# A recommender block on one core: GpSimd's totals group by group, their squares on ScalarE

## What was changed

GpSimd makes `fm_rest` and `fm_total` for each group by itself, still behind all its gathers, and no longer squares. ScalarE squares and sums the totals of all eight groups: those of group g - 2 in turn g of its loop, groups 4 and 5 behind the loop, groups 6 and 7 at the end as before; VectorE's sum of squares is gone. VectorE makes the scaled one-hot ahead of `fm_take` and the plain one-hot behind the next group's low parts and projection sum. ScalarE's bias copy for tile 6 (`seed(6)`) goes from the end of turn 1 to turn 2, behind the inputs there, and behind the loop `fm_scale` of group 6 goes ahead of `seed(15)`.

```diff
@@ GpSimd
             for g in range(GROUPS):
                 pool.wait_ge(user_in[g], 16 * TILES_PER_GROUP)
-            pool.wait_ge(fm_taken, GROUPS - 2)
-            add_rest(slice(0, TAIL), 1)
-            nc.gpsimd.tensor_tensor(out=fm_total[:, 0:TAIL, :], in0=fm_sum[:, 0:TAIL, :],
-                                    in1=fm_rest[:, 0:TAIL, :], op=ALU.add).then_inc(totals_ready, 1)
-            pool.wait_ge(totals_ready, 1)
-            nc.gpsimd.tensor_tensor(out=fm_sq[:, 0:TAIL, :], in0=fm_total[:, 0:TAIL, :],
-                                    in1=fm_total[:, 0:TAIL, :], op=ALU.mult).then_inc(squares_ready, 1)
-            for g in range(GROUPS - 2, GROUPS):
                 pool.wait_ge(fm_face_done, g + 1)
-                add_rest(tiles(g), g - (GROUPS - 2) + 2)
+                nc.gpsimd.tensor_tensor(out=fm_rest[:, tiles(g), :], in0=fm_small[:, tiles(g), SMALL:SMALL + EMB],
+                                        in1=user_rows[:, tiles(g), :], op=ALU.add).then_inc(users_added, 1)
+                pool.wait_ge(users_added, g + 1)
                 pool.wait_ge(fm_taken, g + 1)
                 nc.gpsimd.tensor_tensor(out=fm_total[:, tiles(g), :], in0=fm_sum[:, tiles(g), :],
                                         in1=fm_rest[:, tiles(g), :], op=ALU.add).then_inc(totals_ready, 1)
@@ ScalarE
             def total_norms(g):
 
-                act.wait_ge(totals_ready, g - (GROUPS - 2) + 2)
+                act.wait_ge(totals_ready, g + 1)
                 for t in range(g * TILES_PER_GROUP, (g + 1) * TILES_PER_GROUP):
-                    last = nc.scalar.activation(total_out[:, t - TAIL, :], fm_total[:, t, :], ACT.Square,
+                    last = nc.scalar.activation(total_out[:, t, :], fm_total[:, t, :], ACT.Square,
                                                 accum_out=sum_sq[:, t:t + 1])
                 last.then_inc(sum_sq_done, 1)
...
                 else:
+                    if g == 2:
+                        seed(6)
                     seed(2 * g + 3)
                     fm_scale(g, parity)
+                    total_norms(g - 2)
                     seed(2 * g + 4)
                 hidden_hi(g + 1, 1 - parity, 0)
...
                 if g == 1:
                     fm_scale(1, 1)
                     seed(5)
-                    seed(6)
                 user_norms(g)
 
             inputs_hi(GROUPS - 1, 1)
+            fm_scale(GROUPS - 2, 0)
             seed(TILES - 1)
-            fm_scale(GROUPS - 2, 0)
             seed(TILES)
+            total_norms(GROUPS - 4)
+            total_norms(GROUPS - 3)
             user_norms(GROUPS - 2)
@@ VectorE
                 else:
                     output_dots(2 * g)
                     visual_lo(g + 2, parity)
+                    merge_scale(g + 2, parity)
+                    scaled_hot(g + 2, parity)
                     fm_take(g, parity)
-                    make_hots(g + 2, parity)
                 hidden_lo(g + 1, 1 - parity, 0)
                 hidden_lo(g + 1, 1 - parity, 1)
                 sum_projection(g + 2)
+                if g > 1:
+                    plain_hot(g + 2, parity)
...
             fm_take(GROUPS - 2, 0)
-            dve.wait_ge(squares_ready, 1)
-            link(nc.vector.reduce_sum(sum_sq[:, 0:TAIL], fm_sq[:, 0:TAIL, :], axis=AX))
             output_dots(TILES - 4)
...
-            dve.wait_ge(sum_sq_done, 2)
+            dve.wait_ge(sum_sq_done, GROUPS)
```

More of the change, by code:

```diff
@@ L26 @@
 FM_COLS = TAB_COLS + REST_COLS
-TAIL = TILES - 2 * TILES_PER_GROUP
 ALONE = TILES - 2
@@ L45, in rec_program @@
     ACT = mybir.ActivationFunctionType
-    AX = mybir.AxisListType.X
     ctx = ExitStack()
@@ L123, in rec_program @@
         fm_total = sb("fm_total", [P, TILES, EMB])
-        fm_sq = sb("fm_sq", [P, TILES, EMB])
         norm_out = sb("norm_out", [P, TILES, EMB])
-        total_out = sb("total_out", [P, TILES - TAIL, EMB])
+        total_out = sb("total_out", [P, TILES, EMB])
         sum_sq = sb("sum_sq", [P, TILES])
@@ L219, in rec_program @@
         totals_ready = sem("totals_ready")
-        squares_ready = sem("squares_ready")
         sum_sq_done = sem("sum_sq_done")
@@ L308, in gather_users @@
                     ).then_inc(user_in[t // TILES_PER_GROUP], 16)
[L310 to L314, removed]
             nc.gpsimd.memset(fold_bias[:], 0.0).then_inc(bias_zeroed, 1)
```

## The computation

```python
face = scale * tanh(stack([gender_emb[gender], attr_emb[attribute], age_emb[age]]))
embeddings = concatenate([user_emb[user_id], hour_emb[hour], face])        # (2048, 5, 64)
so = square(embeddings.sum(axis=1)) - square(embeddings).sum(axis=1)
fm = fm_w[:, cols].sum(axis=2).T + fm_b + 0.5 * so.sum(axis=1)[:, None]
x = concatenate([embeddings.reshape(2048, 320), visual @ visu_w.T + visu_b])
x = relu(x @ w1.T + b1)          # 512
x = relu(x @ w2.T + b2)          # 512
return softmax(fm + x @ w3.T + b3, axis=1)
```

## Where the time went without the edit

| | before |
|---|---|
| median of 3 runs | 90.05 us (89.67 to 90.08) |
| profiled execution: time, span | 89.76 us, 87.5 us |
| TensorE busy | 80.7 us, 92% of the span |
| VectorE busy | 60.4 us, 69% |
| ScalarE busy | 49.4 us, 56% |
| GpSimd busy | 40.2 us, 46% |
| chain that ended last, by engine | PE 67%, DVE 24%, ACT 4% |
| granted TensorE clock, mean | 1.0 |
| layer 2 of one tile in the chain, 59.87 to 62.68 us | 2.8 us |

### Profiler output for the unedited kernel

One profiled execution on the slowest core, in us unless ns is written; L12 is line 12 of the kernel. 1 busy time (PEld: TensorE's weight loads), 2 busy tenths in 40 slices (PEclk: granted clock), 3 DMA queues, 4 the chain that ended last, 5 costly groups with the idle time before them and its releaser, 6 DMA issues.

```text
span 87.5 us, 1382 instructions
## 1 busy us (share of the span) xinstructions
PE 80.7 (92%) x451; PEld 66.4 (76%) x451; DVE 60.4 (69%) x152; ACT 49.4 (56%) x150; POOL 40.2 (46%) x48
## 2 busy tenths in 40 slices
PE   4999989999999999699999999999999898999930
PEld 1356668779789878598799878978898668888920
DVE  1715979995799997795549554955399958185751
ACT  1717659678875845983747464756475071970210
POOL 3476000878777777877787730000059804131210
PEclk9999999999999999999999999999999999999999
DMA  0999998999999998831111010000000000000000
GB/s 5 272 299 215 321 224 293 407 399 355 223 222 143 60 31 26 24 14 1 1 8 1 1 1 0 0 0 0 7 0 0 0 0 0 0 0 0 0 0 8
DMA packets 5351, 7.79 MB, mean 89 GB/s; under 512 B 1633, under 2 KB 2145, under 8 KB 5346
## 3 DMA queue, kind: packets, MB, share of 16 engines
q1 hardware_dynamic: 4320, 7.18, 23.7%
q0 software_dynamic: 1024, 0.54, 17.8%
q10 hardware_dynamic: 2, 0.00, 0.0%
HBM read 7.71 MB, written 0.02 MB: 88 GB/s over the span
## 4 chain that ended last, share of the span: by engine, by line
PE 67%; DVE 24%; ACT 4%; issue 3%; ACTq 0%; DVEq 0%
PE ps_l L838 9%; PE ps_l L840 8%; PE ps_l L841 8%; PE ps_l L885 6%; DVE dot_sink L607 4%; DVE h_lo L583 4%; DVE hot_scaled L555 3%; PE ps_h L793 3%; DVE hot L550 3%; PE ps_h L794 3%; PE ps_h L800 3%; PE ps_h L801 3%; PE ps_h L804 3%; PE ps_xa L776 2%; PE ps_l L858 2%
## 5 line engine op out<-in xcount | busy, mean ns | idle before, releaser
L305 POOL DMA_INDIRECT user_rows<-user_emb,emb_idx x16 | 16.2, 1013 | 13.5 <-DMA w_raw<-w 7.1
L838 PE MATMUL ps_l<-w_hi,h_hi 128*128 128x512 f32 x52 | 21.2, 407 | 0.3 <-DVE h_lo L583 0.3
L840 PE MATMUL ps_l<-w_lo,h_hi 128*128 128x512 f32 x52 | 20.5, 395 | 0.0
L841 PE MATMUL ps_l<-w_hi,h_lo 128*128 128x512 f32 x52 | 20.5, 394 | 0.0
L323 POOL DMA_INDIRECT fm_rows<-fm_user,fm_idx x16 | 15.2, 949 | 4.9 <-issue 4.9
L607 DVE SCALAR_TENSOR_TENSOR dot_sink<-ps_l,w_diff 128x512 f32<-128x512 f32 x13 | 8.9, 688 | 10.6 <-PE ps_l L841 10.6
L433 ACT ACTIVATE ps_l<-out_b 128x512 f32<-128x512 f32 x15 | 9.0, 598 | 5.3 <-DVE dot_sink L607 5.3
L841 PEld LDWEIGHTS ps_l<-w_hi,h_lo 128*128 128x128 f32 x52 | 9.8, 188 | 2.4
L312 POOL TENSOR_TENSOR fm_rest<-fm_small,user_rows 128x128 f32<-128x128 f32 (+1 forms) x3 | 2.8, 946 | 18.9 <-DVE fm_sum L597 13.4
L838 PEld LDWEIGHTS ps_l<-w_hi,h_hi 128*128 128x128 f32 x52 | 9.8, 188 | 2.2 <-issue 0.4
L840 PEld LDWEIGHTS ps_l<-w_lo,h_hi 128*128 128x128 f32 x52 | 9.8, 188 | 1.7
(11 more groups left out here) (149 smaller groups left out, 168.2 us busy)
## 6 DMA issues: line engine op xcount, KB each, us to landing
vis_in<-visual SPq DMA_DIRECT2D x8, 256.0 KB, 7.7
lookup_in<-lookup_inputs SPq DMA_DIRECT2D x8, 256.0 KB, 8.5
w_raw<-w SPq DMA_DIRECT2D x4, 256.0 KB, 6.7
out_b<-out_rows SPq DMA_DIRECT2D x1, 768.0 KB, 8.5
fold_w_sb<-fold_w SPq DMA_DIRECT2D x1, 512.0 KB, 3.6
user_rows<-user_emb,emb_idx POOLq DMA_INDIRECT x16, 8.9
w_raw<-hidden_w SPq DMA_DIRECT2D x1, 256.0 KB, 4.3
fm_rows<-fm_user,fm_idx POOLq DMA_INDIRECT x16, 3.4
```

The lines of the kernel that those rows point to most:

```text
L305: nc.gpsimd.indirect_dma_start(out=user_rows[:, t, :], out_offset=None, in_=user_emb, in_offset=bass.IndirectOffsetOnAxis(ap=emb_idx[:, t: ...
L838: nc.tensor.matmul(o, hi, r(w2_hi[:, k, :]), start=(k == 0 and tile < ADDED_TILES), stop=False, skip_group_check=True)
L840: nc.tensor.matmul(o, hi, r(w2_lo[:, k, :]), start=False, stop=False, skip_group_check=True)
L841: last = nc.tensor.matmul(o, r(h_lo[:, parity, k, tc]), r(w2_hi[:, k, :]), start=False, stop=(k == KT - 1), skip_group_check=True)
```

## Expected

The prediction took TensorE to bound the kernel, busy for 92% of the span, with VectorE and ScalarE feeding it. Its terms summed as 90.05 + 13.4 - 0.6 + 2.0 = 104.9 us, range 102.3 to 107.2 us.

## On the chip

Run time went up by 15.0%.

The change makes the kernel 15% slower: 103.63 us (median of 6, 102.33 to 105.49) beside 89.94 us in the same series, a ratio of 1.150 with a 95% interval of 1.141 to 1.160. The profiled execution took 103.86 us, its span is 102.0 us against 87.5.

A forecast was written before the change was run, and what follows sets the result against it.

The forecast's parts named there:

- ScalarE reaches the squares long before the total exists: Loop turn g = 2: ScalarE would wait some 15 us for group 0's total, made at about 52.1 us behind GpSimd's gathers.
- 2 of the 15 us are slack, TensorE loses 13.4: Turn 2: layer 1 of group 3 evicted at 53.2 us, not 37.77; about 2 of 15.4 us slack, TensorE loses 13.4.
- gains ahead of the stall vanish in it: Before ScalarE's wait in turn 2: any time the change saves there would not shorten the kernel; counted as nothing.
- way to the other side: Strongest opposing case: first totals there by 37 us, ScalarE never stands, short waits fall away, about 88.8 us; faster 0.02.
- minus 0.6 us behind the stall: Last groups: TensorE's waits on VectorE of 0.28 and 0.34 us should go, as long GpSimd additions are gone; minus 0.6 us.
- 2 us for the clock: After TensorE's rest of 13 us: a layer-2 tile of 2.8 us would take twice that at the lower clock; estimated 2 us.
- The sum: Whole kernel: 90.05 + 13.4 - 0.6 + 2.0 = 104.9 us; slower 0.97.

## Afterwards

### Why the prediction was right

It forecast 104.9 us (102.3 to 107.2), and 103.63 us was measured.

**The main cause.** ScalarE comes to the squares of group 0's totals at 36 us, in turn g = 2 of its loop over the groups. GpSimd makes that total only behind all of its gathers, at 51.9 us. ScalarE takes its instructions in order, so for 15.8 us neither the bias copy nor the eviction of the next group's layer 1 nor the copy that TensorE's transposes need gets its turn, and TensorE stands still for 13.45 us. With that one wait put into the old kernel and no work moved, it took 103.6 us; with the whole change but the squares at places that ScalarE reaches later, 87.3 us; with the squares in place and the first totals made ahead of GpSimd's second set of gathers, 87.95 us. The wait, with the lower TensorE clock behind it, accounts for the loss, and the moved work adds none to it. Of the 14.5 us by which the traced span grew, the later start of TensorE's transposes makes 12.8 and the lower clock 2.6, and 0.9 came back.

**The step "ScalarE reaches the squares long before the total exists"** held, and came from two timelines laid side by side: the end of GpSimd's last gather, 51.0 us, and the time at which ScalarE stood at that place in its order, about 37 us. The total was forecast for 52.1 us and came at 51.9.

**The step "2 of the 15 us are slack, TensorE loses 13.4"**: ScalarE was to evict layer 1 of the next group 15.4 us late, at 53.2 us, and the next inputs were to follow 2.4 us behind it. The mechanism held: the eviction came at 52.92 us and the inputs 2.46 us behind it, 13.3 us later than in the old trace. But TensorE stands still for the copy ahead of its transposes and not for these inputs. The copy starts at 54.00 us instead of 39.27, 14.7 us later, and 1.9 of that was slack; the transposes start 12.8 us later (54.52 against 41.70). So the term was 0.6 us too large as a loss of TensorE. That its listed wait is 13.45 us, nearly the forecast 13.4, is chance: TensorE came to that point 0.8 us sooner than before (its last layer-2 matmul starts at 40.67 us against 41.48), and waits that much longer.

**The step "gains ahead of the stall vanish in it"** held. The change also takes away a wait of 0.8 us that TensorE had for the low parts of its inputs in this turn. It shows as 0.8 us more to wait: the end of the stall is set by GpSimd's gathers, whatever the others do before. Without the stall the gains count: the two kernels that avoid it took 87.3 and 87.95 us, 2 to 3% under the old one (the intervals of their ratios end at 0.982 and 0.990). The prediction's way to the other side, first totals there in time, stood at 88.8 us; with the first totals made early, the 87.95 is 0.85 below that.

**The term "minus 0.6 us behind the stall"** was somewhat small. With 54 matmuls on zeros added to the changed kernel, to keep TensorE busy during the stall, the granted clock read 1.00 behind it, and the way from the transposes to the end took 44.9 us, against 45.8 in the old kernel: 0.9 us less. The two short waits that were named, 0.28 and 0.34 us, are gone, and they are the whole of it: from the start of one matmul to the next these two steps took 0.73 and 0.74 us in the old kernel and take 0.29 and 0.23 in the changed one. The reason given, that GpSimd's long additions are gone, isn't shown by itself, as VectorE's one-hots were also put in another order and no run changes one without the other.

**The term "2 us for the clock"**, an estimate from a tile of 2.8 us taking twice as long, was of the right kind and 0.6 us small in the traced execution; the 2.8 us that twice the tile would add is nearer than the 2 that was put. Behind the rest the granted clock read 0.50 for 5.9 us, which is the lower of the two levels (1.2 of 2.4 GHz), and 12 layer-2 matmuls went at 0.427 us a step instead of 0.233: 12 x 0.194 = 2.3 us. With TensorE kept busy as said, the way from the transposes to the end was 2.6 us shorter (44.9 us instead of 47.5). The Trainium skill, "TensorE: Matmul & The Clock Gate", section "Wait — 56ns, not 53.3ns?", gives 426.7 ns from start to start for 512 columns at the lower clock; the trace agrees with 0.427 us. For the full clock it gives 215.7 ns, where the fp32r matmuls here, each with a weight load of its own, take 0.233 us: here the measurement holds.

**The sum** lands 1.3 us high, and that it comes so near is partly luck. Its terms were off in ways that nearly cancel: 13.4 was put where the starts of the transposes in the two traces differ by 12.8, 2.0 where 2.6 was lost, and 0.6 where 0.9 came back; 12.8 + 2.6 - 0.9 = 14.5 us is the difference of the two traced spans. The forecast added 14.8 us to 90.05; the medians differ by 13.7. Between the 14.5 and the 13.7 lie 0.4 us by which the time outside the span is shorter in the changed kernel's profiled execution (1.9 against 2.3 us), and 0.4 by which the two profiled executions differ from their medians. Single executions of the changed kernel range over 3 us.

### What to carry to other kernels

Before an instruction is moved on an engine that works in order, look up in the old trace when that engine gets to the new place and when the value it will wait for is made; if the maker stands behind a long row of transfers in its own order, as GpSimd did here with 16 gathers of 1.25 us each, the wait lasts for the rest of that row, here 15.8 us, and it holds up all that follows on the waiting engine. A loop over groups hides this: of the eight groups' squares only the first group's had to wait for a total. The mend is as cheap as the fault: the same work, with the first three groups' totals ahead of or between those 16 gathers, or with the early groups' squares up to two turns later, made the kernel 2 to 3% faster instead of 15% slower.

### What the runs showed of the hardware

TensorE's granted clock fell to half during a rest of 13.5 us in the changed kernel, and during one of 11 us in the old kernel with the wait alone. The return wasn't of one length: behind the stall the clock read 0.50 over 5.9 us in the first, and 0.51 over 3.9 us in the second. With 54 matmuls on zeros in the rest its mean over the execution was 1.0, rounded, in two executions of four and 0.98 in the others.

VectorE's two one-hot operations took 1.94 and 2.13 us in the old kernel where GpSimd's long additions ran beside them. VectorE's timeline there, with GpSimd's behind it:

```profile
64.51 1.94 DVE L550 TENSOR_SCALAR hot<-lookup_in,early 128x256 fp32r<-128x256 int32 x1
66.38 2.13 DVE L555 SCALAR_TENSOR_TENSOR hot_scaled<-lookup_in,early,scale_part 128x256 fp32r<-128x256 int32 x1
```

```profile
64.38 1.92 POOL L312 TENSOR_TENSOR fm_rest<-fm_small,user_rows 128x768 f32<-128x768 f32 x1 [13.38 <-DVE fm_sum L597]
66.38 1.84 POOL L332 TENSOR_TENSOR fm_total<-fm_sum,fm_rest 128x768 f32<-128x768 f32 x1
```

They end 0.15 and 0.29 us behind the additions, and the medians over the execution are 0.35 us for the plain one-hot and 0.48 for the scaled one. The old kernel with the wait alone shows the same, 1.93 and 2.12 us. With additions of 0.46 us the plain one-hot's longest is 0.41 us in the changed kernel, and 0.50 and 0.55 in the two kernels that avoid the stall. Not every VectorE instruction is held up: the two `h_lo` behind these, which read one operand from PSUM, ran from 68.43 us beside GpSimd's squares (68.30 us, 1.53 us long) and took 1.27 us together, where the median of one is 0.68. The Trainium skill, "SBUF — State Buffer", section "Who interferes with whom", says that VectorE and GpSimd share a pair of ports, that a VectorE instruction needs it which has two inputs in SBUF or runs in a two-port mode, as `tensor_scalar` can, and that whoever comes second is blocked for the other's whole instruction; the ends of these rows agree. No kernel was run that tells this apart from another reason.
